# A fused Mamba-style and mixture-of-experts block on one core: projection and output rows in four 64x64 tiles, and the jobs placed anew

## The chip, the cores and the metric

One NeuronCore of a Trainium2 chip runs the whole program. The metric is the device time of one execution in microseconds. TensorE (PE) multiplies into PSUM, which has eight banks of 2 KB for each of 128 partitions; VectorE (DVE), ScalarE (ACT) and GpSimd (POOL) work on SBUF, and the first two also read PSUM; SyncE (SP) issues most transfers. Every engine has its own queue of instructions in order, and semaphores tie the queues together.

## The reference, cut to what matters

The input is 32 images of 16 by 16 positions with 64 channels, 8192 rows of 64. Two blocks follow one another, each added to its own input.

```python
u = layernorm(x)                                  # rows of 64
x_ssm, B, C, dt = split(u @ W_in)                 # 128 + 16 + 16 + 8 columns
dA = softplus(dt + dt_bias) * -exp(A_log)
KV = einsum('bls,blhp->bhsp', B, x_ssm * dA)      # one state per image and head
y  = einsum('bls,bhsp->blhp', C, KV) + x_ssm * D
x  = x + layernorm(y) * gamma @ W_out + beta @ W_out
f  = layernorm(x)
w  = softmax over the two largest of f @ Wg + bg  # 8 experts
x  = x + sum_e w_e * (gelu(f @ W1_e + b1_e) @ W2_e + b2_e)
```

All eight experts are computed for all rows; the gates are zero where an expert was not chosen.

## The kernel before, in words

**Groups and tiles.** The images are worked in eight groups of four; a group is eight tiles (`TILES`) of 128 rows, two tiles an image. Where float32 accuracy is wanted from 16-bit matmuls, an operand is split into a high and a low part and three products are summed (high·high, high·low, low·high).

**First block, per group.** VectorE takes statistics of the input rows (`stats_in`), centres and scales them and splits them into `us` (`project_turn`, `split_inputs`); TensorE turns them into `ut` in PSUM (`transposes`, L617) and ScalarE copies that out (`copy_inputs`). In `ut` the 64 high and the 64 low channels of a row stand one above the other over 128 partitions, so one matmul of 128 rows sums both parts. The projection multiplies by the 152 columns of `vbd_hi`, then `vbd_lo`: `project_half` (L640, groups 0 to 3, whole array) and `project_part` (L654, later groups, two tiles of 128x64, in three parts), copied out by `copy_half` and `copy_part`. The step sizes (`step_inputs`, `soften` on ScalarE with two functions, `steps`) are computed for batches of groups (`BATCHES`, L45). `scale_v` and `split_v` prepare v; `kv_of` (L678), `kg_of` (L697) and `rg_of` (L705) make the state into one matrix `rg` of 64 channels by 192 columns (128 of y, 64 of the output) for each image; `rg_of` writes it for both halves of the partitions. `add_constant` (L1069) adds the constant part and splits it. `y_of` (L721) multiplies the rows by `rg`, eight matmuls an image in two tiles; ScalarE takes squares of y and copies the output (`squares`). Then `output_scales` on VectorE, a power, a scaling and an addition on GpSimd (`scale_output`, `add_output`).

**Second block, per group.** `ffn_stats`, a power on GpSimd (`scales`), `ffn_norm`, `ffn_split` on VectorE give `xs`; `flip` (L744) turns it into `xt`, high parts in one half of the columns and low parts in the other, and rows of tiles 0 to 3 on partitions 0 to 63, of tiles 4 to 7 on the rest. `logits` (L756), `top_two`, `ratio` (GpSimd) and `gate_weights` give gates; `turn_weights` (L768) turns them, `copy_wdt` copies them, SyncE stores them to `wd_rows` and spreads them over partitions into `wdb` (L316 to L327), which the weighing needs.

**The loop that sets the order.** A group has 16 units n (an expert's half of the hidden columns for half of the rows). On TensorE, every even n issues `first_product(n)` and `(n + 1)` (four tiles of 64x64), and each n then one `second_piece(n - 4)` (float32, two tiles of 128x64). ScalarE applies gelu to each unit; VectorE weighs two pieces at a time (`weigh`, L1135) six slots behind, and GpSimd adds them (`add_unit`). At the end of a group `split_sum`, `turn_back` (L804) and `add_residual` give the output. All other work is hung by hand on slots of this loop: c is n within its group g, and each engine's block (L413, L569, L849, L1206) has a list of conditions on c that issues the jobs of groups g + 1 to g + 5. First block work for group g + 2 (kv, kg, rg, y) and g + 4 (transposes, projection), and second block work for g + 1, run beside group g. Waits on semaphores keep the PSUM banks apart: banks 6 and 7 (`side`) are shared by the projection parts, kv, kg, rg, y, flips, gates and the output, and banks 4 and 5 take the second product.

Ahead of the loop stands a front with groups 0 to 3's first block work (L820 to L848 on TensorE).

## Time and profile before

| | us |
|---|---|
| median of 3 runs (lowest, highest) | 334.8 (334.62, 336.04) |
| the profiled execution's own time | 335.2 |
| its span, first to last instruction | 333.1 |
| TensorE busy | 284.4 |
| VectorE busy | 233.2 |
| ScalarE busy | 200.9 |
| GpSimd busy | 147.6 |

The span is what the trace shows; about 2.1 us of the execution lie around it. Busy time of TensorE counts an instruction from its start to its modelled end, and several can run at once; the distance between starts is the better price. In a timeline a row may hold several like instructions that followed one another (x8), and its length runs from the first start to the last end; what stands in square brackets is the idle time of the engine ahead of it and what ended that. The loop's first product starts at 60.76; a group's stretch is cut at the first product of its unit 0.

### The profile page before, as it was taken

What the parts mean: (1) busy time and instruction counts of PE and PEld (TensorE: products, weight loads), DVE (VectorE), ACT (ScalarE), POOL (GpSimd) and SP (SyncE); (2) the same over time, 40 slices, a digit from 0 to 9 for tenths busy, and PEclk for the clock granted to TensorE, in tenths of its full rate; (3) what the DMA queues carried; (4) which work ended last, traced back from release to release, by engine and by line L of the source; (5) the groups of instructions that cost most, each with busy time, mean ns of one, the idle gap of its engine ahead of it and who ended that gap; (6) DMA issues with size and microseconds to landing.
All of it is one profiled execution on the core that took longest, in us unless ns stands there. A gap on an engine that the chain in (4) does not pass through costs nothing.

```text
span 333.1 us, 8500 instructions
## 1 busy us (share of the span) xinstructions
PE 284.4 (85%) x3348; PEld 134.1 (40%) x3348; DVE 233.2 (70%) x726; ACT 200.9 (60%) x299; POOL 147.6 (44%) x125
## 2 busy tenths in 40 slices
PE   0556513996999998999999988999999999999991
PEld 0445402543444542444444433444444433433331
DVE  5998667676999888988957569567675847451423
ACT  1263442682776689667676796576756666666540
POOL 4460414137448445573564134814551582442143
PEclk9999755899899999999999999999999999999996
DMA  3960000008106401270138010901280137108110
GB/s 79 229 150 2 2 0 0 3 7 209 45 3 154 104 2 33 66 193 2 33 81 179 3 33 7 238 16 34 57 202 2 33 100 159 33 6 211 43 32 31
DMA packets 17311, 23.49 MB, mean 71 GB/s; under 512 B 4836, under 2 KB 12664, under 8 KB 17272
## 3 DMA queue, kind: packets, MB, share of 16 engines
q1 hardware_dynamic: 16504, 22.87, 28.2%
q8 instruction: 26, 0.43, 0.6%
q10 hardware_dynamic: 768, 0.09, 0.2%
q14 instruction: 13, 0.11, 0.1%
HBM read 20.59 MB, written 2.36 MB: 69 GB/s over the span
## 4 chain that ended last, share of the span: by engine, by line
PE 47%; DVE 8%; issue 4%; POOL 2%; ACT 2%; POOLq 1%; DVEq 0%; ACTq 0%
PE bank L800 22%; PE bank L786 17%; POOL acc L395 2%; PE bank L717 2%; DVE wy L1152 1%; PE bank L738 1%; PE bank L753 1%; DVE idx L1110 1%; DVE gate L1126 1%; PE bank L816 1%; PE bank L692 1%; ACT h L576 1%; DVE out_s L1170 1%; PE bank L666 1%; DVE top L1103 1%
## 5 line engine op out<-in xcount | busy, mean ns | idle before, releaser
L576 ACT ACTIVATE h<-bank,b_c 128x1024 f32<-128x1024 f32 x128 | 139.2, 1119 | 54.9 <-PE bank L786 54.9
L800 PE MATMUL bank<-h,w_s 128*64 128x512 f32 x512 | 124.7, 607 | 1.9 <-DVE acc L1152 1.9
L395 POOL TENSOR_TENSOR acc<-acc,wy 128x512 f32<-128x512 f32 x48 | 62.7, 1307 | 126.1 <-DVE wy L1152 126.1
L786 PE MATMUL bank<-xt,w_hi 64*64 64x512 f16 x1024 | 78.8, 383 | 0.2
L1152 DVE SCALAR_TENSOR_TENSOR wy<-bank,b_c,wdb 128x512 f32<-128x512 f32 x48 | 35.8, 747 | 32.3 <-PE bank L800 32.3
L800 PEld LDWEIGHTS bank<-h,w_s 128*64 128x64 f32 x512 | 31.2, 136 | 63.4 <-issue 63.4
L786 PE MATMUL bank<-xt,w_lo 64*64 64x512 f16 x512 | 49.4, 376 | 0.0
L786 PEld LDWEIGHTS bank<-xt,w_hi 64*64 64x64 f16 x1024 | 24.0, 106 | 30.9 <-ACT h L576 10.6
L907 DVE BATCH_NORM_STATS2 st<-x 128x6 f32<-128x64 f32 x128 | 17.7, 210 | 7.4 <-POOL x L380 6.5
L359 POOL TENSOR_TENSOR x<-x,bw 128x512 f32<-128x512 f32 x8 | 11.5, 1444 | 20.8 <-DVE xc L929 18.7
L524 ACT ACTIVATE sq<-bank 128x256 f32<-128x256 f32 x32 | 12.4, 389 | 13.5 <-PE bank L738 13.5
L786 PEld LDWEIGHTS bank<-xt,w_lo 64*64 64x64 f16 x512 | 15.0, 107 | 12.8 <-issue 0.2
L365 POOL TENSOR_TENSOR rstd<-veps,neg_half 128x8 f32<-128x8 f32 x8 | 13.5, 1688 | 11.2 <-DVE veps L921 11.2
L353 POOL TENSOR_TENSOR rstd<-veps,neg_half 128x8 f32<-128x8 f32 x8 | 14.0, 1752 | 8.1 <-DVE u L936 5.0
L1152 DVE SCALAR_TENSOR_TENSOR acc<-bank,b_c,wdb 128x512 f32<-128x512 f32 x16 | 12.0, 748 | 7.8 <-PE bank L800 7.8
L370 POOL TENSOR_TENSOR rstd_y<-veps_y,neg_half 128x8 f32<-128x8 f32 x8 | 13.2, 1645 | 9.0 <-DVE veps_y L1090 8.4
L626 PE MATMUL bank<-ident,us 128*64 128x128 f16 x128 | 6.8, 267 | 12.1 <-DVE us L1041 12.1
L1170 DVE TENSOR_TENSOR out_s<-bank,x 128x512 f32<-128x512 f32 x8 | 5.5, 689 | 16.5 <-PE bank L816 16.5
L738 PE MATMUL bank<-rg,ut 128*64 128x192 bf16 x128 | 13.5, 255 | 4.1 <-DVE rg_lo L1081 1.7
L536 ACT COPY xt<-bank 128x1024 f16<-128x1024 f16 x8 | 8.1, 1012 | 11.5 <-PE bank L753 11.5
L717 PE MATMUL bank<-kg,wc_t 128*64 128x192 f32 x128 | 13.9, 366 | 1.2 <-ACT xt L536 1.2
L385 POOL TENSOR_TENSOR egap<-e_const,gap 128x8 f32<-128x8 f32 x8 | 13.2, 1646 | 3.7 <-DVE gap L1108 2.9
(135 smaller groups left out, 440.8 us busy)
## 6 DMA issues: line engine op xcount, KB each, us to landing
...
w_vbd<-in_L_conv_W_in_dram ACTq DMA_DIRECT2D x2, 36.0 KB, 3.0
```

The source lines that it names most:

```text
L353: pool.tensor_tensor(rstd[:, :], veps[:, :], neg_half[:, :], ALU.pow).then_inc(S["rstd_ready"], 1)
L365: pool.tensor_tensor(rstd2[:, :], veps2[:, :], neg_half[:, :], ALU.pow).then_inc(S["rstd2_ready"], 1)
L370: pool.tensor_tensor(rstd_y[:, :], veps_y[:, :], neg_half[:, :], ALU.pow).then_inc(S["rstd_y_ready"], 1)
L385: pool.tensor_tensor(egap[:, :], e_const[:, :], gap[:, :], ALU.pow).then_inc(S["egap_ready"], 1)
L395: pool.tensor_tensor(to, to, wy[unit % WBUFS][:, :], ALU.add).then_inc(S["acc_added"], 1)
L576: act.activation(h32[n % BUFS][:, :], z_p[n % 2][:, :], ACT.Gelu, bias=b_c[:, block:block + 1], scale=1.0 / WSCALE).then_inc(S["h_ready"], 1)
L717: ins = pe.matmul(rg_p[rows, b // 2, b % 2 * RG:(b % 2 + 1) * RG], wc_t[:, b, rows], kg[:, :], start=(b % 2 == 0), stop=True, skip_group_c ...
L738: ins = pe.matmul(y[rows, j * RG:(j + 1) * RG], ring(ut, g)[:, t * P + rows.start:t * P + rows.stop], w[:, b * RG:(b + 1) * RG], start=(j ...
L786: ins = pe.matmul(z_p[n % 2][SIDES[side], HALF * k:HALF * (k + 1)], w[rows, cols], xt[g % 2][rows, HALF * part:HALF * (part + 1)], start=( ...
L800: ins = pe.matmul(y_p[half][side * C:(side + 1) * C, :], w2_s[:, hidden_block(n), :], h32[n % BUFS][:, half * HALF:(half + 1) * HALF], sta ...
L907: ins = dve.bn_stats(s[:, t, :], src[:, t * C:(t + 1) * C])
L1152: dve.scalar_tensor_tensor(out=to, in0=y_p[half], scalar=b_c[:, UNITS + pair:UNITS + pair + 1], in1=wdb[:, pair, half * HALF:(half + 1) * ...
```

## The change

Projection and output rows are multiplied in four tiles of 64x64. For that `ut` takes the layout of `xt`: high parts in one half of the columns, low parts in the other, tiles 0 to 3 on partitions 0 to 63 and 4 to 7 on 64 to 127. Each of two parts of a projection (`project`) and each of two calls of `y_of` has 24 matmuls: two row tiles, three products, two halves of the output's partitions, two halves of the input's. The results of the two input halves go to two banks (`both`, `vbd_pair`). `rg_of` makes, for each half of the partitions, only the two images whose rows lie there, so `rg` has 384 columns for 768, and `add_constant` works on these. ScalarE copies two parts a group for three, and squares and copies twice for four times, over twice the columns. The turned gates move from bank 7 to columns of bank 6, and several waits change with the banks. On all engines the jobs stand at other slots; on VectorE the weighing comes first in a slot, `top_two` is cut in four (`gate_logits`, `top_values`, `top_places`, `top_marks`), the step sizes' inputs are taken four slots ahead of the rest, and `split_v` moves from behind `scale_v` to slot 0. In the second product nothing changes. SyncE's block is unchanged.

The diff, with leading blanks cut; calls in the front follow the new names and are left out, as are the functions' old bodies, which stand above.

```diff
@@ -234,8 +230,9 @@
-rg_p = banks[3][:, :].rearrange("p (k n) -> p k n", k=2)[:, :, 0:IMAGES // 2 * RG]
-y_side = (1, 0, 1, 0)
+rg_p = side[0][:, 0:2 * RG]
+both = banks[3][:, :].rearrange("p (i n) -> p i n", i=2)
+y_both = both[:, :, 0:2 * RG].rearrange("p i (j n) -> p i j n", j=TPI)
...
@@ -253,9 +250,13 @@
+def vbd_pair(g, k):
+
+    return (vbd_p[k] if g < FRONT else banks[3])[:, :].rearrange("p (i n) -> p i n", i=2)
...
@@ -271,6 +272,10 @@
+
+def turned_gates(g):
+
+    return bank(5)[0:EXPERTS * TILES, 0:P] if g == 0 else side[0][0:EXPERTS * TILES, 2 * P:3 * P]
...
@@ -415,22 +420,23 @@
-        if n == 3:
+        if n == 1:
             ratio(0)
         if g + 1 < GROUPS:
-            if c == (2 if g > 0 else 4):
+            if c == (0 if g > 0 else 4):
                 scale_output(g + 1)
-            if c == (3 if g > 0 else 5):
+            if c == (2 if g > 0 else 5):
                 add_output(g + 1)
-            if c == 7:
+            if c == (6 if g > 0 else 7):
                 scales(g + 1)
-            if c == 13:
+            if c == (11 if g > 0 else 13):
                 ratio(g + 1)
-        if g + 5 < GROUPS:
-            if c == 5:
-                scales_in(g + 5)
-            if c == 12:
-                add_beta(g + 5)
+        if n == 6:
+            scales_in(5)
+        if g + 5 < GROUPS and c == (4 if g > 0 else 8):
+            add_beta(g + 5)
+        if g + 6 < GROUPS and c == (9 if g > 0 else 11):
+            scales_in(g + 6)
...
@@ -540,27 +527,29 @@
             act.wait_ge(wd_stored, 16 * g)
-        act.copy(wdt[:, :], gate_bank(g)[0:EXPERTS * TILES, 0:P]).then_inc(S["wdt_sbuf"], 1)
+        if 0 < g and g + 2 < GROUPS:
+            act.wait_ge(S["kvt_psum"], g + 3)
+        act.copy(wdt[:, :], turned_gates(g)).then_inc(S["wdt_sbuf"], 1)
...
@@ -575,40 +564,35 @@
-        if n < 2:
-            squares(1, 2 * n)
-            squares(1, 2 * n + 1)
-        if n == 4:
+        if n == 1:
+            squares(1, 0)
+        if n == 3:
+            squares(1, 1)
+        if n == 5:
             copy_wdt(0)
-        if c == 0 and g > 0:
+        if c == 1 and g > 0:
             copy_wdt(g)
         if g + 2 < GROUPS:
-            if c == (1 if g > 0 else 3):
+            if c == (1 if g > 0 else 5):
                 copy_kvt(g + 2)
-            if c == (3 if g > 0 else 4):
+            if c == (7 if g > 0 else 9):
                 copy_kg(g + 2)
-            if c == (7 if g > 0 else 8):
+            if c == 13:
                 squares(g + 2, 0)
-            if c == 13:
+            if c == 15:
                 squares(g + 2, 1)
-            if c == 14:
-                squares(g + 2, 2)
-            if c == 15:
-                squares(g + 2, 3)
-        if g + 1 < GROUPS and c == 9:
+        if g + 1 < GROUPS and c == (7 if g > 0 else 10):
             flip_out(g + 1)
         if g + 4 < GROUPS:
-            if c == (1 if g > 0 else 3):
+            if c == (1 if g > 0 else 5):
                 copy_inputs(g + 4)
-            if c == (4 if g > 0 else 5):
+            if c == (3 if g > 0 else 7):
                 copy_part(g + 4, 0)
-            if c == 8:
+            if c == (5 if g > 0 else 8):
                 copy_part(g + 4, 1)
-            if c == 10:
-                copy_part(g + 4, 2)
-        if n == UNITS + 11:
+        if n == UNITS + 9:
             soften(2)
-        if n == 3 * UNITS + 11:
+        if n == 3 * UNITS + 9:
             soften(3)
...
@@ -616,14 +600,16 @@
...
-        if g > FRONT:
-            pe.wait_ge(S["wdt_sbuf"], g - FRONT + 1)
+        if g >= FRONT:
+            pe.wait_ge(S["o_copied"], part_count(g - 3, 2))
         for t in range(TILES):
-            for rows in SIDES:
-                ins = pe.transpose(ut_psum(g)[rows, t * P:(t + 1) * P], us[:, t, rows], ident16[:, :])
+            for part, cols in enumerate(SIDES):
+                to = part * HALF + t % HT * P
+                ins = pe.transpose(ut_psum(g)[SIDES[t // HT], to:to + P], us[:, t, cols], ident16[:, :])
...
@@ -637,35 +623,26 @@
-    def project_half(g, k):
...
+        if g >= FRONT and k == 0:
+            pe.wait_ge(S["kvt_sbuf"], g - 1)
+            pe.wait_ge(S["wdt_sbuf"], g - 3)
+        if g >= FRONT and k == 1:
+            pe.wait_ge(S["vbd_sbuf"], part_count(g, 1))
+        to, inputs = vbd_pair(g, k), ring(ut, g)
+        for j in range(2):
+            for part, w in ((0, vbd_hi), (0, vbd_lo), (1, vbd_hi)):
+                for side in range(2):
+                    at = part * HALF + (2 * k + j) * P + side * C
+                    for i, rows in enumerate(SIDES):
+                        ins = pe.matmul(to[SIDES[side], i, j * VBD:(j + 1) * VBD], inputs[rows, at:at + C],
+                                        w[rows, :], start=(j == 0 and part == 0 and w is vbd_hi), stop=True,
+                                        skip_group_check=True)
         ins.then_inc(S["vbd_psum"], 1)
...
@@ -697,6 +674,10 @@
+        if g >= 2:
+            pe.wait_ge(S["wdt_sbuf"], g - 1)
+            if g + 2 < GROUPS:
+                pe.wait_ge(S["vbd_sbuf"], part_count(g + 2, 2))
...
@@ -706,47 +687,43 @@
-            pe.wait_ge(S["o_copied"], IMAGES)
-            pe.wait_ge(S["xt_sbuf"], 1)
-        if g >= 2:
-            if g + 2 < GROUPS:
-                pe.wait_ge(S["vbd_sbuf"], part_count(g + 2, 1))
-            pe.wait_ge(S["wdt_sbuf"], g - 1)
-        for b in range(IMAGES):
-            for rows in SIDES:
-                ins = pe.matmul(rg_p[rows, b // 2, b % 2 * RG:(b % 2 + 1) * RG], wc_t[:, b, rows], kg[:, :],
-                                start=(b % 2 == 0), stop=True, skip_group_check=True)
+            pe.wait_ge(S["o_copied"], part_count(0, 2))
+        if g > 2:
+            pe.wait_ge(S["out_added"], g - 2)
+        for j in range(2):
+            for i, rows in enumerate(SIDES):
+                ins = pe.matmul(rg_p[rows, j * RG:(j + 1) * RG], wc_t[:, 2 * i + j, :], kg[:, :],
+                                start=(j == 0), stop=True, skip_group_check=True)
         ins.then_inc(S["rg_psum"], 1)
...
+    def y_of(g, k):
+        if k == 0:
             pe.wait_ge(S["rg_sbuf"], g + 1)
+            if g >= 2:
+                pe.wait_ge(S["lg_ready"], g)
+        else:
+            pe.wait_ge(S["o_copied"], part_count(g, 1))
+        inputs = ring(ut, g)
+        for j in range(TPI):
+            for part, w in ((0, rg_hi), (0, rg_lo), (1, rg_hi)):
+                for side in range(2):
+                    at = part * HALF + (2 * k + j) * P + side * C
+                    for i, rows in enumerate(SIDES):
+                        ins = pe.matmul(both[SIDES[side], i, j * RG:(j + 1) * RG], inputs[rows, at:at + C],
+                                        w[rows, k * RG:(k + 1) * RG],
+                                        start=(j == 0 and part == 0 and w is rg_hi), stop=True,
+                                        skip_group_check=True)
+        ins.then_inc(S["y_psum"], 1)
...
+    def flip(g):
+
+        pe.wait_ge(S["xs_ready"], g + 1)
+        pe.wait_ge(S["o_copied"], part_count(g, 2))
+        if g > 0:
             pe.wait_ge(S["lg_ready"], g)
+            if g + 3 < GROUPS:
+                pe.wait_ge(S["vbd_sbuf"], part_count(g + 3, 2))
...
@@ -768,9 +745,11 @@
     def turn_weights(g):
         pe.wait_ge(S["wd_ready"], g + 1)
-        if 0 < g and g + 1 < GROUPS:
-            pe.wait_ge(S["o_copied"], IMAGES * (g + 1) + 3)
-        pe.transpose(gate_bank(g)[0:EXPERTS * TILES, 0:P], wd[:, :, :].rearrange("p e t -> p (e t)"),
+        if g > 0:
+            pe.wait_ge(S["o_copied"], part_count(min(g + 2, GROUPS), 0))
+        if g > 1:
+            pe.wait_ge(S["out_added"], g - 1)
+        pe.transpose(turned_gates(g), wd[:, :, :].rearrange("p e t -> p (e t)"),
                      ident[:, :]).then_inc(S["wdt_psum"], 1)
...
@@ -806,11 +785,10 @@
         pe.wait_ge(S["acc_split"], 2 * g + 2)
-        if g + 5 < GROUPS:
-            pe.wait_ge(S["vbd_sbuf"], part_count(g + 5, 3))
+        if g + 1 < GROUPS:
+            pe.wait_ge(S["wdt_sbuf"], g + 2)
         if g + 3 < GROUPS:
-            pe.wait_ge(S["rg_sum"], g + 4)
-        pe.wait_ge(S["o_copied"], min(IMAGES * (g + 3), IMAGES * GROUPS))
+            pe.wait_ge(S["kg_sbuf"], g + 4)
...
@@ -851,49 +829,48 @@
         if n % 2 == 0 and n < GROUPS * UNITS:
             first_product(n)
             first_product(n + 1)
+        if n == 8:
+            project(4, 1)
+        if n == 10:
+            flip(1)
         if n == LAG + 2:
             pe.wait_ge(S["wdt_sbuf"], 1)
         if n >= LAG:
             second_piece(n - LAG)
         if n == 0:
             logits(0)
-        if n < 2:
-            y_of(1, 2 * n)
-            y_of(1, 2 * n + 1)
+        if n == 1:
+            y_of(1, 0)
+        if n == 3:
+            y_of(1, 1)
         if n == 4:
             turn_weights(0)
+        if 0 < g < GROUPS and c == 1:
+            turn_weights(g)
+        if g + 2 < GROUPS and c == (1 if g > 0 else 5):
+            kv_of(g + 2)
+        if g + 4 < GROUPS:
+            if c == (1 if g > 0 else 5):
+                transposes(g + 4)
+            if c == (3 if g > 0 else 7):
+                project(g + 4, 0)
+            if c == 5 and g > 0:
+                project(g + 4, 1)
+        if g + 2 < GROUPS and c == (7 if g > 0 else 9):
+            kg_of(g + 2)
+        if g + 1 < GROUPS and c == 7 and g > 0:
+            flip(g + 1)
+        if 0 < g < GROUPS and c == 9:
+            turn_back(g - 1)
+        if g + 2 < GROUPS and c == 11:
+            rg_of(g + 2)
+        if g + 1 < GROUPS and c == (9 if g > 0 else 11):
+            logits(g + 1)
         if g + 2 < GROUPS:
-            if c == (1 if g > 0 else 3):
-                kv_of(g + 2)
-            if c == (3 if g > 0 else 4):
-                kg_of(g + 2)
-            if c == (5 if g > 0 else 6):
-                rg_of(g + 2)
-            if c == (7 if g > 0 else 8):
+            if c == 13:
                 y_of(g + 2, 0)
-            if c == 13:
+            if c == 15:
                 y_of(g + 2, 1)
-                y_of(g + 2, 2)
-            if c == 15:
-                y_of(g + 2, 3)
-        if g + 4 < GROUPS:
-            if c == (1 if g > 0 else 3):
-                transposes(g + 4)
-            if c == (3 if g > 0 else 4):
-                project_part(g + 4, 0)
-            if c == (7 if g > 0 else 8):
-                project_part(g + 4, 1)
-            if c == 9:
-                project_part(g + 4, 2)
-        if g + 1 < GROUPS:
-            if c == 9:
-                flip(g + 1)
-            if c == 11:
-                logits(g + 1)
-            if c == 15:
-                turn_weights(g + 1)
-        if 0 < g < GROUPS and c == 11:
-            turn_back(g - 1)
...
@@ -1202,50 +1189,65 @@
+    first, last = range(HT), range(HT, TILES)
     for n in range(GROUPS * UNITS + LAG + 2):
         g, c = n // UNITS, n % UNITS
         unit = n - LAG - 2
-        if g + 1 < GROUPS and c == 8:
+        if unit >= 0 and unit % 2 == 0:
+            weigh(unit // 2)
+        if n == 0:
+            gate_logits(0)
+            top_values(0)
+            top_places(0, first)
+            top_places(0, last)
+            top_marks(0)
+        if n == 2:
+            gate_weights(0)
+        if g + 2 < GROUPS and c == 0 and g > 0:
+            split_v(g + 2)
+        if g + 1 < GROUPS and c == (0 if g > 0 else 4):
+            output_scales(g + 1)
+        if n == 4:
+            stats_in(5)
+        if g + 1 < GROUPS and c == (4 if g > 0 else 6):
+            ffn_stats(g + 1)
+        if g + 5 < GROUPS and c == (2 if g > 0 else 6):
+            project_turn(g + 5, False)
+            split_inputs(g + 5)
+        if g + 1 < GROUPS and c == (6 if g > 0 else 8):
             ffn_norm(g + 1)
             ffn_split(g + 1)
-        if unit >= 0 and unit % 2 == 0:
-            weigh(unit // 2)
-        if n == 2:
-            top_two(0)
-            gate_weights(0)
+        if 0 < g < GROUPS and c == 8:
+            split_sum(g - 1, 0)
+            split_sum(g - 1, 1)
+        if n == UNITS + 8:
+            step_inputs(2)
+        if n == 3 * UNITS + 8:
+            step_inputs(3)
+        if g + 6 < GROUPS and c == (8 if g > 0 else 10):
+            stats_in(g + 6)
+        if g + 1 < GROUPS and c == (10 if g > 0 else 12):
+            gate_logits(g + 1)
+        if 0 < g < GROUPS and c == 10:
+            add_residual(g - 1)
+        if g + 2 < GROUPS and c == 12:
+            add_constant(g + 2)
         if g + 1 < GROUPS:
-            if c == (1 if g > 0 else 3):
-                output_scales(g + 1)
-            if c == 5:
-                ffn_stats(g + 1)
-            if c == 12:
-                top_two(g + 1)
-            if c == 14:
-                gate_weights(g + 1)
-        if g + 2 < GROUPS and c == 6:
-            add_constant(g + 2)
-        if n == UNITS + 11:
-            step_inputs(2)
+            if c == (10 if g > 0 else 12):
+                top_values(g + 1)
+                top_places(g + 1, first)
+            if c == (12 if g > 0 else 14):
+                top_places(g + 1, last)
+        if n == UNITS + 12:
             steps(2)
-        if n == 3 * UNITS + 11:
-            step_inputs(3)
+        if n == 3 * UNITS + 12:
             steps(3)
+        if g + 1 < GROUPS and c == 14:
+            top_marks(g + 1)
+            gate_weights(g + 1)
         if g + 3 < GROUPS and c == 14:
             scale_v(g + 3)
-            split_v(g + 3)
-        if g + 5 < GROUPS:
-            if c == 2:
-                stats_in(g + 5)
-            if c == 10:
-                project_turn(g + 5, False)
-                split_inputs(g + 5)
-        if 0 < g < GROUPS:
-            if c == 9:
-                split_sum(g - 1, 0)
-                split_sum(g - 1, 1)
-            if c == 11:
-                add_residual(g - 1)
```

## Rows read from the trace of the kernel before

**Rows 1.** Stretches, one per group: start:end, length, busy time (instructions) by engine, clock, DMA

```profile
60.80:97.80 37.00, 33.62 (x439) 16.38 (x438) 30.97 (x118) 24.25 (x42) 17.63 (x12) 0.95 0.25 60
97.80:133.80 36.00, 34.11 (x430) 15.72 (x433) 31.62 (x93) 27.57 (x42) 18.52 (x13) 1.00 0.28 69
133.80:167.20 33.40, 33.40 (x429) 15.87 (x433) 30.98 (x86) 22.59 (x34) 18.52 (x13) 1.00 0.28 74
167.20:203.00 35.80, 33.97 (x429) 15.58 (x429) 22.93 (x76) 27.45 (x42) 14.77 (x11) 1.00 0.29 69
203.00:234.80 31.80, 31.80 (x381) 14.21 (x385) 22.28 (x69) 20.30 (x27) 14.77 (x11) 1.00 0.32 77
266.50:295.00 28.50, 28.14 (x305) 10.50 (x309) 17.55 (x65) 18.36 (x20) 14.82 (x11) 1.00 0.35 85
```

**Rows 2.** Timeline of TensorE, groups 0 and 1: start us, length us, engine, line, operation

```profile
85.52 0.86 PE L753 MATMUL bank<-ident,xs 128*64 128x128 f16 x16
...
86.31 0.63 PE L786 MATMUL bank<-xt,w_hi 64*64 64x512 f16 x8
...
93.18 0.26 PE L738 MATMUL bank<-rg,ut 128*64 128x192 bf16 x2
...
93.95 0.63 PE L786 MATMUL bank<-xt,w_hi 64*64 64x512 f16 x8
...
97.58 0.30 PE L773 MATMUL bank<-ident,wd 128*64 128x128 f32 x1
...
97.81 0.63 PE L786 MATMUL bank<-xt,w_hi 64*64 64x512 f16 x8
...
101.10 0.18 PE L692 MATMUL bank<-b_hi,v 128*128 128x16 f16 x1
...
101.79 0.64 PE L626 MATMUL bank<-ident,us 128*64 128x128 f16 x16
...
102.36 0.63 PE L786 MATMUL bank<-xt,w_hi 64*64 64x512 f16 x8
...
105.87 0.23 PE L666 MATMUL bank<-vbd_hi,ut 128*64 128x152 f16 x2
...
106.36 0.63 PE L786 MATMUL bank<-xt,w_hi 64*64 64x512 f16 x8
...
109.55 1.47 PE L717 MATMUL bank<-kg,wc_t 128*64 128x192 f32 x16
...
110.95 0.63 PE L786 MATMUL bank<-xt,w_hi 64*64 64x512 f16 x8
```

**Rows 3.** Timeline of a first product's loads (PEld) and matmuls in group 1

```profile
102.60 0.12 PEld L786 LDWEIGHTS bank<-xt,w_lo 64*64 64x64 f16 x4
...
102.81 0.39 PE L786 MATMUL bank<-xt,w_lo 64*64 64x512 f16 x4
```

**Rows 4.** Timeline of TensorE, then VectorE, ahead of the loop

```profile
55.31 1.50 PE L753 MATMUL bank<-ident,xs 128*64 128x128 f16 x16 [3.81 <-DVE xs L1067]
...
58.00 2.83 PE L717 MATMUL bank<-kg,wc_t 128*64 128x192 f32 x16 [1.19 <-ACT xt L536]
...
60.76 0.81 PE L786 MATMUL bank<-xt,w_hi 64*64 64x512 f16 x8
...
31.28 0.96 DVE L1076 TENSOR_TENSOR rg<-bank,rg_const 128x768 f32<-128x768 f32 x1 [1.41 <-PE bank L717]
```

**Rows 5.** Timelines of VectorE and GpSimd in group 1

```profile
101.04 0.17 DVE L1090 TENSOR_SCALAR veps_y<-ssq 128x8 f32<-128x8 f32 x1
...
110.23 1.63 POOL L365 TENSOR_TENSOR rstd<-veps,neg_half 128x8 f32<-128x8 f32 x1
...
114.91 0.69 DVE L1067 TENSOR_TENSOR xs<-xf,xs 128x512 f16<-128x512 f32 x1
```

**Rows 6.** SyncE's timeline, and the landings of wd_rows and wdb, 98 to 112 us

```profile
99.98 0.46 SPq L317 DMA_DIRECT2D wd_rows<-wdt  x1
...
DMA to landing us min/median/max: 1.8/5.2/6.4
```

166 lines of the change are left out of this document (56 added, 110 removed).

## The prediction

> **What bounds the kernel now.** I cut the main loop at the first product of each group's unit 0 and read engine busy time per stretch [rows 1]. TensorE is busy in every microsecond of groups 2 and 4, whose lengths, 33.4 and 31.8 us, are therefore the sum of its instructions. Groups 1 and 3 issue the work of group 2 and take 36.0 and 35.8, 2.6 and 2.4 more; group 0 takes 37.0; group 6 has 0.4 idle. VectorE is almost as full in groups 0 to 2 (31.6 of 36.0 and 31.0 of 33.4) and slack from group 3 on. ScalarE and GpSimd are never near full. So a microsecond off TensorE is a microsecond of the loop, unless VectorE's queue takes it back.
>
> Next come the prices, from starts in TensorE's timeline [rows 2]. The output rows of one image pair take 0.77 from their start to the next product, eight steps of two matmuls with 192 columns; a projection part takes 0.49 for six steps of 152. Two equations, 1536r + s = 0.77 and 912r + s = 0.49, give r = 0.449 ns per column and s = 0.08 for the change of tiling. rg takes 1.40 for 16 instructions, transposes 0.57, a flip 0.79, the turned gates 0.23, kv 0.69 with the tiling change, kg 0.32 (what is left of 102.36 to 105.87 after 3.19). A pair of units with its pieces takes 3.19, or 3.27 to the next product (106.36 to 109.55).
>
> **The change, part by part.** *Output rows:* 16 steps a group become 12 steps of four tiles, 4 × 192 × 0.449 = 0.35 saved if four tiles run abreast. *Projection:* likewise 4 × 152 × 0.449 = 0.27 saved. What shows this before the change is the first product: four matmuls of four 64x64 tiles, 376 ns each, are together over in 0.39, so they start within 14 ns, and their four weight loads within 0.12 [rows 3]. *rg:* eight instructions for 16, (1.40 − 0.08) / 2 = 0.66 saved. *Transposes:* they now fill one half of the array after the other, as the flip does: 0.79 − 0.57 = 0.22 lost. A full group gains 0.35 + 0.27 + 0.66 − 0.22 = 1.06; groups 4 and 5, without projection and transposes, 1.0.
>
> The trace has no four-tile matmul under 512 columns, so that price has two ends. Above: the set's weight loads do not hide, 0.12 a set, 12 × 0.12 = 1.44 for each job. Below: column time, 0.82 and 1.03. I take column time, because in two tiles a step of 152 columns already runs at 0.068 with its loads behind it [rows 2].
>
> The Trainium skill, TensorEngine Tiling (Array Packing), section Instruction Overhead, gives each matmul about 60 cycles and warns against tiling a dimension that is already small; 24 matmuls where 12 or 16 stood are what it speaks against. By the four starts within 14 ns it would not decide here; by the rule the two jobs would gain next to nothing (the first rival has the row's price for that).
>
> *VectorE:* adding the constant to rg, 0.96 [rows 4], and the split of rg behind it, of the same size, cover 384 columns for 768: proportionally 0.9 less a group for both, hidden behind TensorE, worth something where VectorE is full. *ScalarE:* fewer, larger copies, hidden in its idle time.
>
> *The front.* The first product at 60.76 waits for this chain: flip 55.31, copy, rg 58.00 [rows 4]. rg no longer waits for the flip's copy (1.2 idle) and is half as long (1.4 saved). Ahead of all that, VectorE sat idle 1.4 for the first rg at 31.28; half an rg gives back about 0.7 of it, the halved constant and split 0.96, the shorter projection 0.3, and slower transposes take 0.2: 1.8 forward. The loop starts about 4.4 early. Not all survives group 0: its first weighing waits for the spread gates, and behind it in VectorE's queue stand now the statistics, the next input's turn and the norm, some 8 us, before the flip that stood at 85.52. Bounds: 1.0 (TensorE's saving alone) and 5.8 (all); I take **−3.0** for front and group 0 together, as VectorE's row there is nearly full.
>
> *Order in groups 1 to 6.* Counting from a group's first product: turned gates move from slot 15 of the group before to slot 1, kg from 3 to 7, the flip from 9 to 7, logits from 11 to 9, turning back from 11 to 9, rg from 5 to 11, rows from 7, 13 and 15 to 13 and 15. VectorE's gate work then ends a pair before TensorE asks for it, and the step computation splits around ScalarE's two functions; these were the waits of groups 1 and 3 and of 6. They go (−2.6, −2.4, −0.4). Late next is the flip. TensorE reaches it after four pairs 13.1, gates 0.23, kv 0.6, transposes 0.79, two parts 0.9 and kg 0.32: at 16.0. Its chain in group 1 ran from the output scales' end at 3.4 (101.21 − 97.81) to the power's end 10.65 later [rows 5], and norm and split add 1.8 (a scaling and a split like the 0.69 there, and a cast). With scales at 3.0 to 3.9, splits end at 15.5 to 16.4: a wait of up to 0.4, and in groups 1 and 3 ScalarE's functions hold the next gelus back a little. I charge 1.0 in group 1, 0.5 in groups 2 and 3.
>
> The gates' spread is later too. The copy now stands after unit 1's gelu and waits for kv's end, 4.1; behind it wait two copies and gelu 2, which TensorE needs only at slot 4. Store issued 4.6, landed 1.8 later, second spread issued 7.0, landed 5.2 later by the median [rows 6]: 12.2, against pieces ready at 11.9. Weighing 0.75, then norm and split 2.5: 15.4, before 16.0 in groups 1 to 3, but TensorE is at the flip by 14.25 in groups 4 and 5, and 13.3 in 6. I charge 0.6 each, half the 1.2 that medians give in 4 and 5, since the first two spreads have the queue to themselves. SP's own order is unchanged.
>
> *Waits added at no charge:* rg for the residual sum (VectorE's slot 10, about 2 ahead; behind it the next pair), the second row call for the first's copy (a pair earlier), projection part 1 for part 0's copy, kg and flip for projection copies (a pair earlier). Without that pair, each would hold TensorE for one copy, about 0.5. GpSimd's beta now stands ahead of the norm's power and waits for the input's centring at slot 2; its 18.5 of 33.4 leave room.
>
> **Sum.** Front and group 0 −3.0; group 1 −1.06 − 2.6 + 1.0 = −2.65; group 2 −1.06 + 0.5 = −0.55; group 3 −1.06 − 2.4 + 0.5 = −2.95; groups 4 and 5 −0.4 each; group 6 −0.4 + 0.6 − 0.23 (its turned gates go to group 7, which pays them) = 0.0, group 7 +0.2; the tail is untouched. Together −9.8: the profiled 335.2 becomes 325.4. The median before was 0.4 lower, so **325.0**.
>
> **Rivals.** *Four tiles do not run abreast (0.15).* Matmuls go out one by one as kv's 24 do, (0.69 − 0.08) / 24 = 25.4 ns each [rows 2]: 48 of them 1.22, 0.40 over the forecast in four projections and 0.19 in seven row jobs, +2.9, time 327.9; with loads at 0.12 a set, +5.4, 330.4. For: no short four-tile row exists. Against: the 14 ns.
>
> *VectorE paces groups 0 to 2 (0.17).* It needs some 30.7 of my 33.4 and 30.1 of 32.9; an in-order queue with a weighing at each head waits for pieces and then cannot catch up. Groups 1 and 2 and the front give nothing: +6.2, 331.2. For: its rows. Against: it loses 0.9, and weighings have a pair of slack.
>
> *Late gates (0.10), the slower side.* If the spread lands at L after a group's first product, the weighing blocks norm and split behind it and TensorE stands at six flips: about 6 × (L − 12.2) beyond the forecast. The slowest landing [rows 6], 6.4, gives 13.4 and 332; one ScalarE job more ahead of the copy, 14.4 and 338. It decides from L = 14.1. For: the move costs 3.3 of lead that nothing else returns. Against: every row lies below that.
>
> *No new wait bites (0.08):* the charged 3.8 vanish, 321.
>
> **Numbers.** The forecast has the remaining 0.50. A measurement of this kernel tells about 0.5%, 1.7 us. All but the late gates are faster; of their 0.10 I put 0.08 beyond the bound with mishaps that come together, and 0.05 in all fall within it: faster 0.87, same 0.05, slower 0.08. The range runs from just under the no-wait case to just past VectorE's, with both ends of the four-tile price inside, and leaves out the late gates and any two mishaps together: 320.5 to 331.5.
>
> **What would show it.** Row calls of about 0.6 and projection parts of 0.45 between starts; rg 0.7; transposes 0.8; first product near 56.4; groups 1 to 3 near 33; TensorE gaps only ahead of the flip. Wrong if row calls take 0.7 or more, if gaps sit at second pieces released by weighings, or if group 0 is as long as its start is early.

## The result, and the profile after

The changed kernel takes 330.92 us (median of 4 runs, 330.75 to 332.57) against 335.42 for the kernel before in the same session: a ratio of 0.988 with a 95% interval of 0.985 to 0.990. It is 4.5 us faster where 9.8 were forecast; 330.92 lies in the range, near its upper end. The profiled execution took 330.84 against the 335.2 of before, 4.4 less.

From the page of the changed kernel, its span and the busy times of the engines:

```profile
span 329.1 us, 8982 instructions
PE 275.3 (84%) x3604; PEld 125.3 (38%) x3604; DVE 231.3 (70%) x726; ACT 197.3 (60%) x258; POOL 147.6 (45%) x125
```

TensorE's busy time fell by 9.1 (284.4 to 275.3), the span only by 4.0. So the work went away about as forecast, and idle time came in for it. Where: the changed kernel in stretches cut at each group's first product, columns as in [rows 1]:

```profile
56.90:95.50 38.60, 33.09 (x482) 16.16 (x485) 29.24 (x131) 24.38 (x32) 19.23 (x13) 0.92 0.25 58
95.50:130.50 35.00, 32.67 (x457) 14.38 (x451) 31.94 (x93) 26.71 (x34) 18.41 (x13) 1.00 0.27 70
130.50:164.30 33.80, 32.43 (x461) 14.51 (x453) 27.51 (x73) 22.31 (x29) 17.00 (x12) 1.00 0.31 73
164.30:197.70 33.40, 32.52 (x461) 14.51 (x453) 23.90 (x76) 26.71 (x34) 14.79 (x11) 1.00 0.31 73
197.70:229.60 31.90, 30.90 (x400) 13.04 (x392) 22.54 (x70) 20.09 (x24) 14.77 (x11) 1.00 0.33 77
...
261.40:291.00 29.60, 28.25 (x313) 10.46 (x301) 18.32 (x64) 18.90 (x20) 14.79 (x11) 1.00 0.34 82
```

Against [rows 1], TensorE's busy time in groups 2 and 4 fell from 33.40 to 32.43 and from 31.80 to 30.90, but these groups, filled to the last microsecond before, now hold 1.4 and 1.0 of idle time. Group 0 became 1.5 longer, at a granted clock of 0.92.

The prices, in TensorE's timeline of group 2 (a job's price is the distance from its start to the next product), answering [rows 2]:

```profile
134.60 0.89 PE L612 MATMUL bank<-ident,us 128*64 128x128 f16 x16
135.42 0.41 PE L765 MATMUL bank<-xt,w_hi 64*64 64x512 f16 x4
...
138.70 0.26 PE L643 MATMUL bank<-vbd_hi,ut 64*64 64x152 f16 x4
...
139.12 0.60 PE L765 MATMUL bank<-xt,w_hi 64*64 64x512 f16 x8
...
155.98 0.82 PE L695 MATMUL bank<-kg,wc_t 128*64 128x192 f32 x8
156.73 0.63 PE L765 MATMUL bank<-xt,w_hi 64*64 64x512 f16 x8
...
160.02 0.28 PE L713 MATMUL bank<-rg,ut 64*64 64x192 bf16 x4
...
160.55 0.60 PE L765 MATMUL bank<-xt,w_hi 64*64 64x512 f16 x8
```

Transposes take 0.82, a projection part 0.42, rg 0.75, a row call 0.53; the forecast had 0.8, 0.45, 0.7 and 0.6.

The start of the loop, in TensorE's timeline, answering [rows 4]:

```profile
54.24 1.18 PE L730 MATMUL bank<-ident,xs 128*64 128x128 f16 x13 [3.81 <-DVE xs L1044]
...
56.94 1.07 PE L765 MATMUL bank<-xt,w_hi 64*64 64x512 f16 x8
```

The first product comes 3.8 us earlier than the 60.76 of before. And the waits inside the loop, from the same timeline; the bracket is TensorE's idle time and who ended it:

```profile
82.60 0.72 PE L730 MATMUL bank<-ident,xs 128*64 128x128 f16 x13 [4.14 <-DVE xs L1044]
...
112.87 0.89 PE L730 MATMUL bank<-ident,xs 128*64 128x128 f16 x16 [1.45 <-DVE xs L1044]
...
122.55 0.63 PE L765 MATMUL bank<-xt,w_hi 64*64 64x512 f16 x8 [0.71 <-ACT h L565]
...
147.83 0.89 PE L730 MATMUL bank<-ident,xs 128*64 128x128 f16 x16 [1.37 <-DVE xs L1044]
...
189.77 0.63 PE L765 MATMUL bank<-xt,w_hi 64*64 64x512 f16 x8 [0.71 <-ACT h L565]
...
213.08 0.89 PE L730 MATMUL bank<-ident,xs 128*64 128x128 f16 x16 [1.00 <-DVE xs L1044]
...
276.21 0.89 PE L730 MATMUL bank<-ident,xs 128*64 128x128 f16 x16 [1.35 <-DVE xs L1044]
```

Six of the seven flips in the loop wait for VectorE's split `xs` (the one in group 5 waits 1.01), 10.3 us in all; only the one in group 3 does not. Behind ScalarE's softplus functions in groups 1 and 3 the next gelus are late, and TensorE waits 0.71 and then 0.16 each time. What delays the flip of group 0 stands in VectorE's timeline:

```profile
73.88 0.75 DVE L1139 SCALAR_TENSOR_TENSOR acc<-bank,b_c,wdb 128x512 f32<-128x512 f32 x1 [4.82 <-DMA wdb<-wd_rows]
74.55 1.10 DVE L884 BATCH_NORM_STATS2 st<-x 128x6 f32<-128x64 f32 x8
...
78.87 0.75 DVE L1139 SCALAR_TENSOR_TENSOR acc<-bank,b_c,wdb 128x512 f32<-128x512 f32 x1
79.54 1.09 DVE L906 SCALAR_TENSOR_TENSOR xc<-msum,x 128x512 f32<-128x512 f32 x1
...
81.85 0.69 DVE L1044 TENSOR_TENSOR xs<-xf,xs 128x512 f16<-128x512 f32 x1
```

The first weighing waits 4.82 for the spread gates. The statistics of group 1, whose input GpSimd had ready at 71.53, stand behind it, then the next input's turn, a second weighing, and only then norm and split.

In groups 1 and 2 the chain to the flip runs beside GpSimd's additions. For group 1, in the timelines of VectorE and GpSimd (compare [rows 5]):

```profile
106.34 1.25 DVE L888 SCALAR_TENSOR_TENSOR m<-st 128x8 f32<-128x8 f32 x1
...
107.60 1.25 DVE L892 SCALAR_TENSOR_TENSOR mq<-mdiff 128x8 f32<-128x8 f32 x1
```

```profile
106.26 1.30 POOL L364 TENSOR_TENSOR x<-x,bw 128x512 f32<-128x512 f32 x1
...
109.18 1.65 POOL L370 TENSOR_TENSOR rstd<-veps,neg_half 128x8 f32<-128x8 f32 x1 [0.36 <-DVE veps L898]
```

Two of VectorE's small operations, 0.17 elsewhere, take 1.25 beside GpSimd's additions, among them the beta that the change moved to slot 4. The power starts at 109.18, 13.7 after the group's first product; it waited last for VectorE's `veps`, 0.36 after GpSimd's last addition.

### The profile page after: what moved, and what is told of

Same layout as the page of the kernel before. It is cut to its first block and busy times, and to the rows that moved or that the text cites. A ratio compares the mean times of both kernels' runs of the same rounds, so it can differ in the third digit from the quotient of the medians.

```text
span 329.1 us, 8982 instructions
## 1 busy us (share of the span) xinstructions
PE 275.3 (84%) x3604; PEld 125.3 (38%) x3604; DVE 231.3 (70%) x726; ACT 197.3 (60%) x258; POOL 147.6 (45%) x125
## 5 line engine op out<-in xcount | busy, mean ns | idle before, releaser
L565 ACT ACTIVATE h<-bank,b_c 128x1024 f32<-128x1024 f32 x128 | 136.2, 1117 | 36.8 <-PE bank L765 36.8
L779 PEld LDWEIGHTS bank<-h,w_s 128*64 128x64 f32 x512 | 32.2, 137 | 62.7 <-issue 61.2
L765 PEld LDWEIGHTS bank<-xt,w_hi 64*64 64x64 f16 x1024 | 25.1, 107 | 31.3 <-ACT h L565 15.8
L370 POOL TENSOR_TENSOR rstd<-veps,neg_half 128x8 f32<-128x8 f32 x8 | 14.0, 1745 | 14.3 <-DVE veps L898 14.3
L730 PE MATMUL bank<-ident,xs 128*64 128x128 f16 x128 | 7.8, 235 | 14.1 <-DVE xs L1044 14.1
L612 PE MATMUL bank<-ident,us 128*64 128x128 f16 x128 | 8.9, 256 | 11.8 <-DVE us L1018 11.8
L364 POOL TENSOR_TENSOR x<-x,bw 128x512 f32<-128x512 f32 x8 | 10.5, 1323 | 16.2 <-DVE xc L906 14.1
L514 ACT ACTIVATE sq<-bank 128x512 f32<-128x512 f32 x16 | 9.6, 601 | 13.1 <-PE bank L713 13.1
L482 ACT ACTIVATE v<-bank 128x512 f32<-128x512 f32 x16 | 9.5, 597 | 9.3 <-PE bank L643 9.3
L643 PE MATMUL bank<-vbd_hi,ut 64*64 64x152 f16 x256 | 11.2, 274 | 3.4 <-ACT ut L476 3.4
```

The costliest lines, as they stand in the source:

```text
L364: pool.tensor_tensor(xg, xg, bw[:, :].unsqueeze(1).to_broadcast([P, TILES, C]), ALU.add).then_inc(S["xbw_ready"], 1)
L370: pool.tensor_tensor(rstd2[:, :], veps2[:, :], neg_half[:, :], ALU.pow).then_inc(S["rstd2_ready"], 1)
L565: act.activation(h32[n % BUFS][:, :], z_p[n % 2][:, :], ACT.Gelu, bias=b_c[:, block:block + 1], scale=1.0 / WSCALE).then_inc(S["h_ready"], 1)
L643: ins = pe.matmul(to[SIDES[side], i, j * VBD:(j + 1) * VBD], inputs[rows, at:at + C], w[rows, :], start=(j == 0 and part == 0 and w is vbd ...
L765: ins = pe.matmul(z_p[n % 2][SIDES[side], HALF * k:HALF * (k + 1)], w[rows, cols], xt[g % 2][rows, HALF * part:HALF * (part + 1)], start=( ...
L779: ins = pe.matmul(y_p[half][side * C:(side + 1) * C, :], w2_s[:, hidden_block(n), :], h32[n % BUFS][:, half * HALF:(half + 1) * HALF], sta ...
```

## The experiments

Each ran against the kernel before on the same chip, 5 rounds, and medians of before lay between 334.86 and 335.42 throughout. I compare with the changed kernel's 330.92. Edits are against the changed kernel unless said otherwise. "Length" of a group is from its first product to the next group's.

**1. The flip two slots later.** The flip and its copy move to slot 9, and logits, the gates' values and places and `ratio` each two slots behind, as in group 0.

```diff
-if g + 1 < GROUPS and c == (7 if g > 0 else 10):
+if g + 1 < GROUPS and c == (9 if g > 0 else 10):
     flip_out(g + 1)
...
-if g + 1 < GROUPS and c == 7 and g > 0:
+if g + 1 < GROUPS and c == 9 and g > 0:
     flip(g + 1)
...
```

> The flip in groups 1 to 6 back at slot 9, with logits at 11 and the gate work at 12 to 14; all else as in the changed kernel. Theory (the flip was put two slots ahead of what its chain from the last rows to the split can reach, so TensorE stands at it): the six waits of 1.0 to 1.45 at the flip, 6.2 us together, vanish and little takes their place: 324.5 to 326 against the changed kernel's 330.9. Rival A (the gates' spread lands late and the weighing at the head of VectorE's queue blocks the norm): the lateness is under two slots, so the same time; this run does not tell it apart. Rival B (VectorE paces these groups whatever the places): the wait moves to the gates, the constant or the second pieces, and the time stays at 329 or above.

Measured: 328.15 (327.14 to 329.12), ratio 0.978 [0.976, 0.981]. The flip waits of groups 1 to 6 are gone, and groups 4, 5 and 6 fall from 31.85, 31.85 and 29.6 to 30.76, 30.76 and 28.15. But group 3 grew from 33.4 to 36.0: in slot 9 the flip's copy, which now waits for TensorE, stands ahead of the softplus functions and their table loads, and the gelu behind them is late. TensorE's timeline and one window there:

```profile
190.06 0.63 PE L765 MATMUL bank<-xt,w_hi 64*64 64x512 f16 x8 [1.87 <-ACT h L565]
...
192.49 2.66 PE L779 MATMUL bank<-h,w_s 128*64 128x512 f32 x8
```

```profile
190.10:192.00 1.90, 1.90 (x24) 0.59 (x24) 1.36 (x14) 1.77 (x2) 1.46 (x1) 0.63 0.00 0
```

The wait of 1.87 cost more than itself: the granted clock behind it was 0.63, and eight matmuls of the second product took 2.66 instead of 1.94. In this execution group 0 grew by 1.6 too: its wait of 4.13 is unchanged, and the granted clock behind it stayed at 0.50 up to 88 us. The profiled execution is the slowest of the five, 329.12, and the edit does not touch group 0, so its 1.6 belongs to this execution and not to the edit. About half of the gain that the theory had came; what group 3 lost, experiment 5 tests.

**2. GpSimd's beta out of the norm's way**, in every group but the first.

```diff
-if g + 5 < GROUPS and c == (4 if g > 0 else 8):
+if g + 5 < GROUPS and c == (12 if g > 0 else 8):
     add_beta(g + 5)
```

> GpSimd adds beta at slot 12 in groups 1 and 2, as before the change, for slot 4; flip still at 7. Theory: GpSimd's three additions run beside VectorE's statistics and stretch two of its small operations from 0.16 to 1.25 each in group 1, and they stand ahead of the power; without beta there the flip's wait in groups 1 and 2 falls from 1.4 to about 0.4 each: 1 to 2.5 us less, 328.5 to 330. Rival A (late gates): nothing, 330.9. Rival B: nothing.

Measured: 329.04 (328.82 to 329.51), ratio 0.982 [0.980, 0.985]. The flip waits of groups 1 and 2 fall from 1.45 and 1.37 to 0.43 and 0.28, their lengths by 1.0 and 1.1; from group 3 on, where no beta is left to add, nothing changes. One addition of 1.3 was some 1 us of the wait in two groups. By which way is not separated: the addition stands ahead of the power in GpSimd's queue, and with it two of VectorE's small operations are stretched where without it one is (106.01, 1.31, in group 1). The power waited last for `veps` in both kernels.

**3. Norm and split ahead of the weighing** in slot 6, from group 1 on. This undoes, at one slot, that VectorE weighs first.

```diff
+if 0 < g and g + 1 < GROUPS and c == 6:
+    ffn_norm(g + 1)
+    ffn_split(g + 1)
 if unit >= 0 and unit % 2 == 0:
     weigh(unit // 2)
...
-if g + 1 < GROUPS and c == (6 if g > 0 else 8):
+if n == 8:
     ffn_norm(g + 1)
     ffn_split(g + 1)
```

> In groups 1 to 6 norm and split of the next group stand ahead of slot 6's weighing on VectorE. Rival A (late gates block the norm): the flip's waits vanish, about 5 us less, 326. Theory: the scaling already waits 0.5 to 0.8 for GpSimd's power with the weighing in front of it, so only the centring is won, at most 0.4 a group: 329 to 330.9. Rival B: no change or a little slower, as the weighing comes later.

Measured: 333.72 (332.76 to 335.73), ratio 0.995 [0.993, 0.997]. Not faster but 2.8 slower than the change, so the theory misses as well: all flip waits of groups 1 to 6 that there were are longer (1.97, 1.89, 1.42, 1.42, 1.40). Group 1's, in TensorE's timeline:

```profile
112.90 1.31 PE L730 MATMUL bank<-ident,xs 128*64 128x128 f16 x16 [1.97 <-DVE xs L1044]
```
In group 2 VectorE stands idle 1.61 for GpSimd's power, with the weighing behind it that it did meanwhile in the changed kernel. Behind the waits of groups 1 and 2 the granted clock fell (0.56 from 112.9 to 115) in the profiled execution, the slowest of eight. So weighings that wait for late gates are not what holds the flip in groups 1 to 6, and weighing first is worth its place. The trace of the changed kernel says the same: in groups 1 to 6 only one weighing waited for a spread, 0.53 in group 3 (176.45), the group whose flip did not wait.

**4. Group 0's queue on VectorE**: the statistics of group 1 ahead of the first weighing, norm and split right behind it, the next input's turn after; their old places in group 0 go.

```diff
+if n == 6:
+    ffn_stats(1)
 if unit >= 0 and unit % 2 == 0:
     weigh(unit // 2)
+if n == 6:
+    ffn_norm(1)
+    ffn_split(1)
...
-if g + 5 < GROUPS and c == (2 if g > 0 else 6):
+if g + 5 < GROUPS and c == (2 if g > 0 else 8):
     project_turn(g + 5, False)
```

> Group 0 only: VectorE takes the statistics of group 1 ahead of the first weighing, and norm and split right behind it, the next input's turn after the second weighing. Theory: VectorE stands idle for 4.8 us at the first weighing, which waits for the spread gates, with the flip's chain behind it; with the statistics done in that time the flip's wait of 4.1 in group 0 falls under 0.5: 3 to 4 us less, 327 to 328. Rival A: the spread itself bounds group 0, TensorE waits at a second piece instead, less than 1 won. Rival B (VectorE is full there): less than 1 won.

Measured: 328.97 (328.12 to 329.28), ratio 0.981 [0.979, 0.984], 1.0 above the theory's 327 to 328. Group 0 falls from 38.5 to 33.65: the wait of 4.14 is gone, and with it a cold clock. TensorE's timeline:

```profile
78.61 0.72 PE L730 MATMUL bank<-ident,xs 128*64 128x128 f16 x13
...
82.19 0.63 PE L765 MATMUL bank<-xt,w_hi 64*64 64x512 f16 x8
...
109.88 0.89 PE L730 MATMUL bank<-ident,xs 128*64 128x128 f16 x16 [2.80 <-DVE xs L1044]
```

From flip to next product 3.58, in the changed kernel 5.26 (82.60 to 87.86). But group 1 gives back 2.0 of the 4.9: it starts earlier, VectorE is busy there in 33.83 of 37.00, and the flip in slot 7 waits 2.80.

**5. Experiment 1 with softplus two slots later**, its steps at slot 14.

```diff
-if n == UNITS + 9:
+if n == UNITS + 11:
     soften(2)
...
-if n == UNITS + 12:
+if n == UNITS + 14:
     steps(2)
```

> The late flip of the first experiment, and ScalarE's two softplus functions of groups 1 and 3 two slots later (slot 11 instead of 9, the steps made from them at slot 14 instead of 12). Theory (in the first experiment the copy behind the flip, 1.0, came to stand ahead of the three table loads in the same slot, so the next gelu came 1.66 and 1.87 late; and the 1.87 was long enough to drop TensorE's granted clock, 0.69 over the 5.5 us after it): the waits fall back to under 0.9 each and the clock stays at 1.00 in group 3: 328.15 - 0.8 - 1.0 - 1.8 = 324.5, 323.5 to 325.5, groups 1 and 3 near 33.7. Rival (the table loads hold ScalarE for 4.5 us wherever they stand, and the wait is theirs): the waits move to the slot behind and stay near 1.7: 327.5 to 328.5.

Measured: 324.02 (323.79 to 324.52), ratio 0.967 [0.965, 0.969], the theory's range. The waits behind softplus are 0.16 in group 1 and 0.42 and 0.16 in group 3, the clock is 1.00 there, the groups take 33.33 and 33.34. Of the longer waits in the loop only group 0's 4.14 is left.

**6. All together**: the edits of 1, 2, 4 and 5.

> Together: flip at slot 9, softplus at slot 11, GpSimd's beta for the new input at slot 12, and in group 0 the statistics of group 1 ahead of the first weighing with norm and split right behind it. Theory (the waits are places in queues, and each goes when its place changes): group 0 near 33.7 as in the fourth experiment, groups 1 to 3 between 32.4 and 33.7, 4 and 5 near 30.8, 6 near 28.2: 5 below the kernel of the run beside this one, 318.5 to 321.5. Rival (VectorE paces groups 0 to 2, where it is busy 29 to 32 of 33 to 38, so what group 0 gives is taken back in group 1, as 2.0 of 4.9 was in the fourth experiment): group 1 stays at 36 to 37 and the whole at 322.5 to 325.

Measured: 319.14 (319.09 to 319.31), ratio 0.953 [0.951, 0.955]: 11.8 below the changed kernel, 15.7 below the one before, the fastest version found. No flip in the loop waits. Its stretches, groups 0 to 3:

```profile
56.40:89.90 33.50, 31.05 (x481) 15.10 (x484) 28.63 (x125) 24.22 (x32) 18.49 (x13) 0.98 0.28 67
89.90:123.90 34.00, 33.19 (x461) 14.55 (x457) 31.30 (x99) 26.75 (x34) 18.73 (x13) 1.00 0.29 72
123.90:156.20 32.30, 32.30 (x457) 14.58 (x449) 25.77 (x73) 22.39 (x29) 16.78 (x12) 1.00 0.32 77
156.20:189.60 33.40, 32.81 (x465) 14.58 (x457) 23.87 (x77) 26.75 (x34) 14.72 (x11) 1.00 0.31 73
```

Group 0 keeps what it gained although VectorE has as much to do as before (the same 726 instructions, 226.3 us in all for 231.3, and 31.30 of 34.00 in group 1), so its load alone does not pace these groups. Single waits for it are left, 0.66 at a row call in group 0 (85.56) and 0.45 for the split of v at the start of group 1 (93.89). Groups 1 and 3 remain 1.6 and 1.0 longer than group 2.

**7. The wait of group 0 filled with work.** The twelve matmuls of unit 11 in group 0 are issued six times over, into the same place.

```diff
-for part, w in ((0, w1_hi), (1, w1_hi), (0, w1_lo)):
+for part, w in ((0, w1_hi), (1, w1_hi), (0, w1_lo)) * (6 if n == 11 else 1):
```

> The changed kernel, with the twelve matmuls of unit 11 of group 0 issued six times over instead of once, so that 3.25 of the 4.14 us in which TensorE waits for the flip are filled with work. Theory (the wait of group 0 costs twice: its own 4.14, and a granted clock of 0.50 for the 4 us behind it, in which flip to next first product takes 5.26 instead of the 3.58 of the fourth experiment): the clock stays at 1.00 and the time falls by 1.7 although more work is done, 330.9 to 329.2. Rival (the matmuls behind the flip are slow for another reason, such as their operands or the traffic beside them, and the fill only costs): no less than 330.9.

Measured: 329.37 (329.12 to 330.12), ratio 0.984 [0.981, 0.986]. More work, 1.55 less time; the interval just touches that of the changed kernel (0.985 to 0.990), so the timelines have to carry the reading. One window of the changed kernel, then the timeline and the same window of this one; the third column from the right is the granted clock:

```profile
84.00:86.00 2.00, 2.00 (x8) 1.12 (x6) 0.96 (x7) 1.70 (x2) 1.39 (x2) 0.50 0.00 0
```

```profile
82.14 0.72 PE L730 MATMUL bank<-ident,xs 128*64 128x128 f16 x13 [0.91 <-DVE xs L1044]
...
85.72 0.63 PE L765 MATMUL bank<-xt,w_hi 64*64 64x512 f16 x8
...
111.23 0.89 PE L730 MATMUL bank<-ident,xs 128*64 128x128 f16 x16 [1.96 <-DVE xs L1044]
```

```profile
84.00:86.00 2.00, 2.00 (x32) 1.37 (x32) 1.46 (x8) 1.10 (x2) 1.39 (x2) 1.00 0.00 0
```

From flip to next product 3.58 again, at full clock. The wait of 4.14 cost 1.68 of clock beside itself. Group 0 falls by 1.95, and group 1's flip, which waits 1.96 for 1.45, gives 0.5 of it back.

**8. The tiles taken apart by order**, in the kernel of experiment 6: the loop over the two row halves of the array outermost. The output rows are changed alike.

```diff
-for j in range(2):
-    for part, w in ((0, vbd_hi), (0, vbd_lo), (1, vbd_hi)):
-        for side in range(2):
-            for i, rows in enumerate(SIDES):
+for i, rows in enumerate(SIDES):
+    for j in range(2):
+        for part, w in ((0, vbd_hi), (0, vbd_lo), (1, vbd_hi)):
+            for side in range(2):
```

> The kernel of the sixth experiment with the loop over the two row halves of the array outermost in the projection and in the output rows: the same matmuls, each into the same place, but never more than two of the four tiles at once. Theory (four tiles run abreast, and a step costs its columns: 84 ns for 192): a row call goes from 0.54 to about 1.05, a projection part from 0.42 to about 0.83, so 1.0 for each of seven groups' rows and 0.8 for each of four groups' projections in the loop, 10.5 less what the waits of groups 0 and 1 hide, and up to 2 in the front: 328 to 332 beside 319.1. Rival (a matmul this short is paced by its issue and its weight load, so it matters little which tile comes next): calls stay under 0.7 and the time under 323.

Measured: 322.09 (321.48 to 323.16), ratio 0.962 [0.959, 0.964]: 2.95 slower than 6, and the theory of 328 to 332 misses. TensorE's timeline of one projection part shows why:

```profile
132.55 0.25 PE L643 MATMUL bank<-vbd_hi,ut 64*64 64x152 f16 x2
...
132.70 0.29 PE L643 MATMUL bank<-vbd_hi,ut 64*64 64x152 f16 x6
...
132.97 0.38 PE L765 MATMUL bank<-xt,w_hi 64*64 64x512 f16 x2
...
133.06 0.23 PE L643 MATMUL bank<-vbd_hi,ut 64*64 64x152 f16 x2
```

Six pairs of one half and six of the other should take 0.8 one after the other; all are started within 0.51. The second half's pairs run beside the first's, a little behind, and two matmuls of the next first product start (132.97) before the part's last pair (133.06). So the order as written did not keep the tiles apart, and this run says nothing of what four abreast are worth.

**9. The wait ahead of the loop filled**, in the kernel of 6: kg of group 1 is issued six times over.

```diff
-for rows in SIDES:
+for rows in SIDES * (6 if g == 1 else 1):
     ins = pe.matmul(kv_of_group(g)[1][rows, :], kvt[:, rows], jw[:, :], start=True, stop=True,
```

> The kernel of the sixth experiment with the matmuls of group 1's kg issued six times over, which fills the 3.81 us that TensorE waits ahead of the loop's first flip with work. Theory (the clock is the price of that wait too: granted 0.50 from 40 us to the first product, whose twelve matmuls take 1.28 instead of 0.65): the flip, rg and the first two products run at full clock, 0.4 on the chain to the first product and 0.6 to 1.2 behind it: 317.6 to 318.4. Rival (what is won there is lost again at the next waits of group 0, those for ScalarE's first functions and for the turned gates): 318.9 to 319.3.

Measured: 319.04 (318.37 to 320.09), ratio 0.952 [0.950, 0.955]: no difference from 6 that can be told. The clock from 54 to 58 us is 0.97 to 1.00 instead of 0.50 to 0.57, and the first product comes at 56.05 instead of 56.41. But the next waits grow, for the turned gates from 0.79 to 1.03 and for the rows from 0.66 to 1.09. The rival holds: these waits are VectorE's, and a TensorE that comes sooner waits longer at them.

**10. The tiles kept apart by a wait**, in the kernel of 8: between the two halves of every part and row call TensorE waits for the last matmul of the first.

```diff
 for i, rows in enumerate(SIDES):
+    if i == 1:
+        ins.then_inc(S["vbd_half"], 1)
+        pe.wait_ge(S["vbd_half"], part_count(g, k + 1))
```

> The eighth experiment with TensorE made to wait, between the two row halves of every projection part and row call, for the last matmul of the first half: now no more than two of the four tiles can be busy. (In the eighth the matmuls of the second half started 0.15 to 0.2 after the first of the call, long before the first half had all been started, so the order as written did not take the tiles apart.) Theory (four abreast is what the change lives on; a step costs its columns, 84 ns for 192 and 65 for 152, in each half in turn, and the wait between adds about 0.17 until the last matmul has ended): a row call goes from 0.54 to about 1.2, a part from 0.42 to about 1.0; 14 row calls and 8 parts in the loop, 9.2 + 4.6, less what the waits of groups 0 and 1 hide, and up to 2 in the front: 331 to 335 beside 319.1, at the level of the kernel before or slower than the changed kernel. Rival (issue and loads pace matmuls this short, and the tiles hardly matter): the wait alone is paid, 22 times 0.17, 322 to 324.

Measured: 334.04 (332.27 to 335.73), ratio 0.997 [0.995, 0.999]: the theory's range, 14.9 above experiment 6. Its timeline:

```profile
137.05 0.25 PE L646 MATMUL bank<-vbd_hi,ut 64*64 64x152 f16 x2
...
137.87 0.40 PE L771 MATMUL bank<-xt,w_hi 64*64 64x512 f16 x1
...
138.05 0.23 PE L646 MATMUL bank<-vbd_hi,ut 64*64 64x152 f16 x2
138.10 0.44 PE L771 MATMUL bank<-xt,w_hi 64*64 64x512 f16 x4
```

From the part's start to where all four tiles work for the product 1.05, against 0.42. Two at a time, with a wait of some 0.2 in each of 22 calls, the best order falls back to the time of the kernel before. By an estimate from these figures the waits themselves are 4.4 of the 14.9, and the rest is what four tiles are worth against two.

## Why the prediction was right and where it was not

| part of the sum | forecast | measured |
|---|---|---|
| front and group 0 | -3.0 | -2.3 |
| group 1 | -2.65 | -0.85 |
| group 2 | -0.55 | +0.45 |
| group 3 | -2.95 | -2.44 |
| groups 4 and 5, each | -0.4 | +0.1 |
| group 6 | 0.0 | +1.1 |
| group 7 and tail | +0.2 | -0.1 |

Measured values are differences of the groups' lengths, and 0.4 more lies around the span.

The time came out 5.4 short of the gain forecast. The step that failed is the charge for TensorE's waits in groups 1 to 6, 3.8 for flips and gelus together, where 7.9 was measured.

*The prices held.* A full group was to give 1.06 and gave 0.97 in TensorE's busy time; groups 4 and 5, 0.90 of 1.0. Column time was the right end of the bounds, and "four tiles not abreast" falls: a part took 0.42, and 1.05 when its halves were kept apart (the tenth run).

*"The flip is late next" was the right wait in the right place, and mis-sized.* For groups 1 to 6 it was charged, gelus included, with 1.0, 0.5, 0.5 and three times 0.6, 3.8 in all; it took 6.2, and the gelus 1.7 (twice 0.71 + 0.16). Group 3 alone had none. TensorE reached the flip as reckoned: 15.95 after the first product in groups 1 and 2, 14.3 in 4 and 5, 13.4 in 6. What was mis-sized stands on the other side. From the end of the output scales to the end of the power the chain took 11.9 and 12.0 in groups 1 and 2 for the 10.65 reckoned, and 10.0 in groups 3 to 6. Most of the difference is GpSimd's beta, which "leaves room" by its share of busy time: without it the wait is 1.0 and 1.1 shorter in groups 1 and 2, by the second run. In groups 4 to 6 the forecast set the flip at 14.25 and 13.3 against splits from 15.5 on, and then charged 0.6, because it took the spread of the gates for what decides and halved that. But no weighing waited for a spread there; VectorE's scaling waited for the power, and splits ended at 15.3, 15.3 and 14.7. The measured 1.0, 1.01 and 1.35 go when the flip moves, by the first run.

*Group 0 is where the queue was seen and not followed.* The prediction named all that stands behind the first weighing, "some 8 us, before the flip", and took -3.0 between bounds instead of adding it up. The flip waited 4.14, more than the 1.88 and 0.69 of before that went there. The mechanism is that of the late-gates rival, weighing ahead of norm, but in the one group for which that rival was not worked out; in groups 1 to 6, for which it was, the third run refutes it, and the store there goes out 4.55 after the first product (100.02), as reckoned. What was not in the sum at all is the clock: 1.68 behind this wait, by the seventh run. The kernel before paid something of the kind too, 0.50 from 82 to 85 us behind its wait of 1.88, and so the group ends only 0.7 short of the forecast: that -3.0 came near is luck, as it was a choice between bounds and not a sum.

*"They go (-2.6, -2.4)" was half right.* The waits of before in groups 1 and 3 went, but by [rows 1] only 1.89 and 1.83 of those lengths were idle time. Around the softplus functions the two groups still are 1.2 and 1.0 longer, flip waits taken off, than group 2 is where nothing waits (32.36, experiment 6). In that version they are 1.6 and 1.0 longer, of which some 0.6 in group 1 stands at its start, at the split of v.

*The front:* the first product came 3.8 early for 4.4. From the flip to it 2.70 where 5.45 stood, 2.75 less for the 2.6 reckoned; the flip itself came 1.07 early (54.24 for 55.31) for 1.8, so the shortfall lies in the chain ahead of it. The term that failed there is the 0.7 for half an rg: VectorE adds the first constant at 31.38, not earlier than the 31.28 of before. The flip and rg run at a granted clock of 0.50 in both kernels, and in the changed one the first product still does: 1.07 for eight matmuls, 0.81 in [rows 4].

*VectorE as the bound* would have given 331.2, the time measured to 0.3, and is wrong all the same: the front and group 0 gave 2.3 where it has nothing, groups 4 to 6 lost what it leaves them, and with the same instructions on VectorE the order of experiment 6 is 11.8 faster. A time that fits a rival is no evidence for its mechanism; the row that decides is whether the engine's own work shrank or only its place.

*Where the expected gain went:* of the 5.4, 4.1 are the waits of groups 1 to 6 beyond their charge, 0.7 front and group 0, and the remaining 0.6 is spread over the groups. Moving jobs, with the same tiles, brought back more than that: the case in which no new wait bites was 321, and experiment 6, which also takes group 0's wait away, reached 319.1.
